# A post-norm attention and binary-weight FFN layer on 8 cores: last FFN quarter in two halves, second norm of the last part in threes, and several changes of order

## The chip, the cores and the metric

One Trainium2 chip, all 8 cores. Every core computes one batch element, with no exchange between cores. The metric is the device time in microseconds of the slowest core, the median of several runs.

## The reference

For each batch element x is [2048 positions, 4096 features], fp32. In short:

```
a   = attention(x)            # 32 query heads, 8 key/value heads of 128, rotary, causal, out @ wo.T
y   = layernorm(x + a)        # no gain, no bias, over the 4096 features, eps 1e-5
s_o = clip(mean_i |W[o,i]|, 1e-8)
f   = (y @ sign(W / s_o).T) * s_o * scale_param     # non-finite values replaced
out = layernorm(y + f)
```

The inputs and the output of the kernel are laid out feature first: 32 blocks of 128 features (partitions) by 2048 positions (columns).

## The kernel before

Everything is feature on partitions, positions on columns. Each engine has its own program, and the programs meet only through semaphores. The order of work is written out by hand in tables at the top of the file.

**Projections.** A tile is 32 accumulating matmuls (one for each block of 128 input features) into one PSUM bank. TILES lists them: 32 key tiles (512 columns), 64 value tiles (L345, 256 columns, x as the weights), then the query tiles (L350, 512 columns). Tiles before NTA = 144 are run by themselves, the other 80 beside the attention. While the value tiles and the first query tiles run, W is loaded in 64 units of 1 MB on SyncE's queue; ScalarE writes its signs as fp8 (L717), VectorE sums its absolute values (L585 to L592), and for each of 16 pairs of output blocks TensorE adds the sums over the partitions with two small matmuls (row_sums, L362, L363). RS_AT says after which tile: three tiles after the place of the last of the four units.

**Attention.** 640 steps (NP), four score blocks' worth each. In step p TensorE does scores(p) (L407 to L413), some four matmuls of the projection that is left (MM_TO, spread over SPAN = 605 steps), and products(p - 2) (L434 to L441); ScalarE does the exponentials (L760, L764), the copies out (L742) and the inverse denominators (L748, L750), GpSimd the causal masks (L1077), VectorE the sums for the denominators and the rotary of the projected queries (L559 to L576). SyncE runs a loop over the steps too: it spills the rotated queries at SPILL_AT, stores the attention output 6 steps after a group's end, loads the queries two groups ahead, and loads attention output (yb, 4096 and 3072 KB) into the memory of the first half of x. From step FILL0 = 614 on, two matmuls of the first output tiles are put into each step, 28 of tile 0 and 28 of tile 1; their weights (wob, 2 MB each) lie in the memory of the second half of x and are loaded when the last projection is done.

**Output projection and first norm.** 128 tiles t (L459), four banks in turn. VectorE adds x (L670), ScalarE squares (L808), GpSimd adds up value and square (L1117, L1120). statistics(j) is two fp32 matmuls with a matrix of 1/4096 that give mean and mean square in every partition (L512, L514); ScalarE and VectorE make the inverse deviation of them (inverse_std, variance). Statistics 0 and 1 come after tile 64 (STAT_C). Normalised pieces are rounded to bf16 into Y.

**FFN and second norm.** 128 tiles t = 32 q + o: quarter q of 512 positions, output block o, 32 matmuls (L538) with the signs (sgb, three buffers of two blocks each) as weights. VectorE scales and clips (L684), then clips and adds y (L688) into one of NZ2 = 37 blocks Z2; ScalarE squares (L826), GpSimd adds up (L1134, L1137). The statistics of quarter q come after the first tile of quarter q + 1 (STAT_D), and its 32 blocks are normalised among that quarter's tiles (L696, L698, NORM_AT) and stored by ScalarE's queue (L817). Quarter 3 has no quarter after it: after statistics(7) VectorE normalises 21 of its blocks (L705, L707, mean and inverse deviation read from PSUM) and SyncE stores them (L1022), GpSimd does 11 (L1142, L1144, from copies in SBUF) and ScalarE stores those (L836).

## Time and profile before

| what | us |
|---|---|
| median of three runs | 3771.33 |
| the three runs | 3765.96, 3771.33, 4026.32 |
| profiled execution, own time | 3762.49 |
| its span (slowest core, 6) | 3760.7 |
| spans of the 8 cores | 3745.9 to 3760.7 |
| TensorE busy on core 6 | 3636.8 (97%) |
| VectorE, ScalarE, GpSimd busy | 1834.6, 1188.2, 1083.1 |

The span is the time from the first to the last instruction of a core; the program's own time is 1.8 us longer. A busy TensorE is one with a matmul under way, its ends are modelled: the listed duration of a matmul (0.38 us) is longer than its spacing (0.216 us), as they overlap. L numbers are lines of the kernel before.

### The profile page before, as it was taken

What the parts mean: (1) busy time and instruction counts of PE and PEld (TensorE: products, weight loads), DVE (VectorE), ACT (ScalarE), POOL (GpSimd) and SP (SyncE); (2) the same over time, 40 slices, a digit from 0 to 9 for tenths busy, and PEclk for the clock granted to TensorE, in tenths of its full rate; (3) what the DMA queues carried; (4) which work ended last, traced back from release to release, by engine and by line L of the source; (5) the groups of instructions that cost most, each with busy time, mean ns of one, the idle gap of its engine ahead of it and who ended that gap; (6) DMA issues with size and microseconds to landing.
All of it is one profiled execution on the core that took longest, in us unless ns stands there. A gap on an engine that the chain in (4) does not pass through costs nothing.

```text
span 3760.7 us, 58159 instructions; the slowest of 8 cores (3745.9 to 3760.7 us)
## 1 busy us (share of the span) xinstructions
PE 3636.8 (97%) x18144; PEld 1768.7 (47%) x18144; DVE 1834.6 (49%) x2807; ACT 1188.2 (32%) x1563; POOL 1083.1 (29%) x1098
## 2 busy tenths in 40 slices
PE   5999999999999999999999999999999999999995
PEld 2448864444444444444434444444444444444442
DVE  0354568866777767777641110232222246556344
ACT  0003332216777777777650000111111011211100
POOL 2100000002333333333233333333333333333334
PEclk9999999999999999999999999999999999999997
DMA  9757987754655555554346444677873357677444
GB/s 164 122 105 196 219 236 217 208 138 78 112 101 113 109 113 105 116 113 84 128 155 216 168 143 153 199 232 225 235 216 116 118 169 241 209 234 235 150 158 136
DMA packets 256844, 609.92 MB, mean 162 GB/s; under 512 B 43296, under 2 KB 96544, under 8 KB 230688
## 3 DMA queue, kind: packets, MB, share of 16 engines
q1 hardware_dynamic: 178928, 410.34, 36.3%
q0 software_dynamic: 25344, 100.67, 17.4%
q10 hardware_dynamic: 52272, 95.18, 7.3%
q8 instruction: 154, 2.52, 0.3%
q14 instruction: 146, 1.20, 0.1%
HBM read 547.37 MB, written 192.94 MB: 197 GB/s over the span
## 4 chain that ended last, share of the span: by engine, by line
PE 92%; DMA 4%; DVE 1%; POOL 1%; issue 1%; ACT 0%; SPq 0%; POOLq 0%; DVEq 0%; ACTq 0%
PE ps_p L350 17%; PE ps_s L538 12%; PE ps_p L538 12%; PE ps_s L459 12%; PE ps_p L459 12%; PE ps_s L350 7%; PE ps_s L345 2%; DMA xtb<-xt 2%; PE ps_s L412 2%; PE ps_s L413 2%; PE ps_pv L439 2%; PE ps_pv L441 2%; PE ps_pv L350 2%; PE ps_den L350 2%; DMA str<-wf_s 2%; PE ps_pv L434 1%
## 5 line engine op out<-in xcount | busy, mean ns | idle before, releaser
L350 PE MATMUL ps_p<-xtb,str 128*128 128x512 bf16 x2880 | 729.3, 380 | 0.0
L764 ACT ACTIVATE pr<-ps_s 128x1024 bf16<-128x1024 f32 x384 | 391.8, 1021 | 183.7 <-PE ps_s L413 159.3
L538 PE MATMUL ps_p<-yb,sgb 128*128 128x512 bf16 x2048 | 447.9, 379 | 0.0
L538 PE MATMUL ps_s<-yb,sgb 128*128 128x512 bf16 x2048 | 447.2, 379 | 0.0
L350 PEld LDWEIGHTS ps_p<-xtb,str 128*128 128x128 bf16 x2880 | 277.3, 98 | 307.5 <-issue 3.2
L1134 POOL TENSOR_TENSOR s<-s,z 128x512 f32<-128x512 f32 x124 | 157.7, 1272 | 558.5 <-DVE z L688 558.5
L1077 POOL TENSOR_SCALAR_AFFINE_SELECT pr<-pr 128x512 bf16<-128x512 bf16 x256 | 172.2, 673 | 503.4 <-ACT pr L760 503.1
L538 PEld LDWEIGHTS ps_p<-yb,sgb 128*128 128x128 fp8e4 x2048 | 200.5, 98 | 242.9 <-issue 2.3
L538 PEld LDWEIGHTS ps_s<-yb,sgb 128*128 128x128 fp8e4 x2048 | 200.3, 98 | 241.7
L1117 POOL TENSOR_TENSOR s<-s,zt 128x512 f32<-128x512 f32 x124 | 157.5, 1270 | 538.8 <-DVE zt L670 538.8
L808 ACT ACTIVATE sq<-zt 128x512 f32<-128x512 f32 x128 | 80.7, 631 | 726.5 <-DVE zt L670 724.4
L350 PE MATMUL ps_s<-xtb,str 128*128 128x512 bf16 x1152 | 258.1, 381 | 39.3 <-DMA xtb<-xt 39.3
L826 ACT ACTIVATE sq<-z 128x512 f32<-128x512 f32 x128 | 80.6, 630 | 629.4 <-DVE z L688 629.4
L760 ACT ACTIVATE pr<-ps_s 128x1024 bf16<-128x1024 f32 (+1 forms) x256 | 202.5, 805 | 146.8 <-PE ps_s L409 124.2
L459 PE MATMUL ps_p<-yb,wob 128*128 128x512 bf16 x1024 | 228.2, 379 | 0.0
L670 DVE TENSOR_TENSOR zt<-ps_p,zt 128x512 f32<-128x512 f32 x64 | 44.3, 692 | 372.8 <-PE ps_p L459 288.3
L459 PE MATMUL ps_p<-b,wob 128*128 128x512 bf16 x1024 | 223.8, 379 | 0.0
L1087 POOL TENSOR_TENSOR at<-pvs,rec 128x512 bf16<-128x512 f32 x128 | 166.2, 1298 | 199.6 <-ACT rec L750 199.6
L459 PE MATMUL ps_s<-yb,wob 128*128 128x512 bf16 x1024 | 223.6, 379 | 0.0
L459 PE MATMUL ps_s<-b,wob 128*128 128x512 bf16 x1024 | 223.6, 379 | 0.0
L634 DVE TENSOR_TENSOR t<-pr 128x512 bf16<-128x512 bf16 (+1 forms) x320 | 141.3, 442 | 123.4 <-ACT pr L764 76.4
L670 DVE TENSOR_TENSOR zt<-ps_s,zt 128x512 f32<-128x512 f32 x64 | 44.3, 692 | 317.5 <-PE ps_s L459 313.9
(140 smaller groups left out, 5155.1 us busy)
## 6 DMA issues: line engine op xcount, KB each, us to landing
wob<-wo_scr SPq DMA_DIRECT2D x32, 2048.0 KB, 9.5
sgb<-sg_scr SPq DMA_DIRECT2D x64, 1024.0 KB, 7.0
wvb<-wf_s SPq DMA_DIRECT2D x40, 1024.0 KB, 7.3
str<-wq_s POOLq DMA_DIRECT2D x32, 1024.0 KB, 10.5
wo_scr<-wo_s POOLq DMA_DIRECT2D x64, 512.0 KB, 8.1
zt<-xt SPq DMA_DIRECT2D x128, 256.0 KB, 7.0
z_scr<-zt ACTq DMA_DIRECT2D x128, 256.0 KB, 5.3
zl<-z_scr SPq DMA_DIRECT2D x128, 256.0 KB, 7.1
```

What stands on the lines that cost most here:

```text
L350: mm = te.matmul(bank(BANK[n]), strip(slot)[:, c * 128:(c + 1) * 128], XT[st // 2][:, c * 1024 + (st % 2) * 512:c * 1024 + (st % 2 + 1) * ...
L459: mm = te.matmul(bank(RING[t % 4]), WO[k % 2][:, c * 256 + (o % 2) * 128:c * 256 + (o % 2) * 128 + 128], x_half(t)[:, c * 1024 + ch * 512: ...
L538: mm = te.matmul(bank(RING[t % 4]), SG[(t // 2) % 3][:, c * 256 + (o % 2) * 128:c * 256 + (o % 2) * 128 + 128], Y[:, (q % 2) * 16384 + c * ...
L634: ve.tensor_add(T1[:, c0:512], first, second).then_inc(padd, 1)
L670: ve.tensor_add(ZT[t % 4][:], bank(RING[t % 4]), ZT[t % 4][:]).then_inc(z_out, 1)
L760: sc.activation(pr[:].rearrange("p (b s) -> p b s", b=2)[:, :, c0:512], ps[:].rearrange("p (b s) -> p b s", b=2)[:, :, c0:512], AF.Exp, sc ...
L764: sc.activation(pr[:], ps[:], AF.Exp, scale=ISCALE).then_inc(exp_out, 1)
L808: sc.activation(SQ[t % 2][:], ZT[t % 4][:], AF.Square).then_inc(sq_out, 1)
L1077: gp.affine_select(view, view, pattern=[[-128, 2], [1, 256]], compare_op=ALU.is_ge, fill=0.0, base=0, channel_multiplier=-1).then_inc(sel_ ...
L1087: gp.tensor_tensor(AT[g % 3][:], PVS[g % 2][:], REC[g % 2][:], op=ALU.mult).then_inc(at_out, 1)
L1117: gp.tensor_tensor(s1, s1, ZT[t % 4][:], op=ALU.add).then_inc(acc_a, 1)
L1134: gp.tensor_tensor(s1, s1, z2[:], op=ALU.add).then_inc(acc2_a, 1)
```

## The change

Eleven edits in one diff.

1. The last FFN quarter is two halves of 256 columns: first all 32 blocks for columns 0 to 255, then all 32 for columns 256 to 511, in reversed order of the pairs of blocks, so that the four pairs of signs that are still in memory are used first and not loaded again. FT lists the 160 tiles. There are four sign buffers, not three.
2. Statistics and sums are made for each half (STATS gets column, width and banks; there are 9 sets, the last two 256 wide). The first half is normalised among the tiles of the second (NORM_AT for 4 parts, PARTS).
3. Only the last half (256 columns) is left for the end. VectorE takes 24 blocks in 8 instruction pairs of three blocks each: Z2 is one tensor now, z2_three is a view of three neighbouring slots, and mean and inverse deviation are read through a view that repeats them three times. GpSimd takes the last 8 blocks, one at a time.
4. SyncE stores three blocks with one DMA.
5. The stores of the second norm count on a ring of 24 semaphores in order of the blocks, and one more for the last ones.
6. The row sums p < 7 run seven tiles after the last unit, not three.
7. The last two query tiles are interleaved in halves of 16 matmuls. When both first halves are done, TensorE signals x_free, and SyncE loads the output weights then, at step XFREE_STEP + 1 = 598, not 606 behind the last projection.
8. FILL0 is 607, not 614. The fill of tile 0 waits for the rotary of query tile NT - 2 alone, that of tile 1 for NT - 1.
9. SyncE spills queries and stores attention output two steps later, and loads the first three query tiles at tile NTA - 5, not NTA - 3.
10. Statistics 0 and 1 come in the middle of output tile 65, not after tile 64.
11. The statistics of the first half of quarter 3 come after the first tile of its second half.

```diff
-    RS_AT.setdefault(UPOS[4 * _p + 3] + 3, []).append(_p)
+    RS_AT.setdefault(UPOS[4 * _p + 3] + (7 if _p < 7 else 3), []).append(_p)
...
+MM = [(NTA + m // IC, m % IC) for m in range(NM - 2 * IC)]
+for _c in (0, 16):
+    for _n in (NT - 2, NT - 1):
+        MM += [(_n, _c + k) for k in range(16)]
...
+XFREE_STEP = [p for p in range(NP) if MM_TO[p] >= NM - IC][0]
...
-FILL0 = 614
+FILL0 = 607
...
-STATS = [(0, (2, 3)), (1, (4, 5)), (0, (2, 3)), (0, (4, 5)), (1, (2, 3)), (0, (4, 5)), (0, (4, 5)), (0, (4, 5))]
+FT = [(q, o, 0, 512) for q in range(3) for o in range(32)]
+FT += [(3, o, 0, 256) for o in range(32)]
+FT += [(3, 2 * (15 - i) + k, 256, 256) for i in range(16) for k in range(2)]
+NFT = len(FT)
+
+SG_LOADS = [m for m in range(80) if not 64 <= m < 68]
+SG_PAIR = [FT[2 * m][1] // 2 for m in range(80)]
+SG_SLOT = [p % 4 for p in SG_PAIR]
...
+STATS = [(0, 512, (2, 3)), (512, 512, (4, 5)), (0, 512, (2, 3)), (0, 512, (4, 5)), (512, 512, (2, 3)),
+         (0, 512, (4, 5)), (0, 512, (4, 5)), (0, 256, (2, 3)), (256, 256, (4, 5))]
 STAT_C = {64: (0, 1)}
-STAT_D = {0: (2,), 32: (3,), 64: (4, 5), 96: (6,)}
+STAT_D = {0: (2,), 32: (3,), 64: (4, 5), 96: (6,), 128: (7,)}
...
-TAIL_P = [o for o in range(32) if o % 3 == 1]
-TAIL_V = [o for o in range(32) if o % 3 != 1]
+TAIL_V = [0, 3, 6, 9, 12, 15, 18, 21]
+TAIL_P = range(24, 32)
...
+    def z2_three(o):
+        k = (96 + o) % NZ2
+        return Z2A[:, k * 512:(k + 3) * 512].rearrange("p (o c) -> p o c", o=3)[:, :, 256:512]
+
+    def three_times(row):
+        return row.unsqueeze(1).broadcast_to([128, 3, 256])
...
+                if t - 1 in STAT_C:
+                    wo_part(t, 0, 16)
+                    for j in STAT_C[t - 1]:
+                        statistics(j)
+                    wo_part(t, 16, IC)
...
             for k, o in enumerate(TAIL_V):
-                z2 = Z2[(96 + o) % NZ2]
-                ve.tensor_tensor(z2[:], z2[:], mean_of(7), op=ALU.subtract).then_inc(nrm_ta, 1)
+                ve.tensor_tensor(z2_three(o), z2_three(o), three_times(mean_of(8)), op=ALU.subtract).then_inc(nrm_ta, 1)
                 ve.wait_ge(nrm_ta, k + 1)
-                ve.tensor_tensor(z2[:], z2[:], rstd_of(7), op=ALU.mult).then_inc(nrm_tb, 1)
+                ve.tensor_tensor(z2_three(o), z2_three(o), three_times(rstd_of(8)), op=ALU.mult).then_inc(nrm_tb, 1)
...
-            for p in range(NP + 8):
-                if p in SPILL_AT:
-                    spill(SPILL_AT[p])
-                if p - 6 in END_AT:
-                    g = END_AT[p - 6]
+            for p in range(NP + 9):
+                if p - 2 in SPILL_AT:
+                    spill(SPILL_AT[p - 2])
+                if p - 8 in END_AT:
+                    g = END_AT[p - 8]
...
-                if p == SPAN + 1:
-                    sy.wait_ge(proj_mm, NT)
+                if p == XFREE_STEP + 1:
+                    sy.wait_ge(x_free, 1)
...
+                sy.dma_start(out=o_out[o:o + 3, :, 3 * 512 + 256:4 * 512].rearrange("o p s -> p o s"),
+                             in_=z2_three(o)).then_inc(st_last, 16)
```

## Rows read from the trace of the kernel before

**Rows 1.** The cores: span and mean granted clock of TensorE.

```profile
core 1: 3757.9 us, clock 0.988
...
core 4: 3757.0 us, clock 0.989
...
core 6: 3760.7 us, clock 0.990
```

**Rows 2.** TensorE's waits, core 6: line, releaser: total us, times, longest.

```profile
PE ps_p L362 <- DVE absp L592: 8.8, 1, 8.8
PE ps_s L412 <- DMA qt<-q_scr: 4.9, 1, 4.9
```

**Rows 3.** The same on cores 1 and 4.

```profile
PE ps_s L512 <- POOL s L1120: 2.2, 1, 2.2
PE ps_p L362 <- DVE absp L592: 2.0, 1, 2.0
...
PE ps_p L362 <- DVE absp L592: 3.0, 2, 2.6
```

**Rows 4.** Stretches of core 6: busy us by engine, clock, DMA share, GB/s.

```profile
400.00:450.00 50.00, 41.22 (x363) 36.33 (x362) 24.78 (x13) 15.04 (x17) 0.00 (x0) 0.90 0.90 223
3080.00:3300.00 220.00, 220.00 (x1013) 99.75 (x1012) 127.17 (x191) 43.03 (x69) 77.52 (x64) 1.00 0.73 223
3503.00:3713.00 210.00, 207.57 (x962) 93.94 (x960) 85.18 (x125) 19.39 (x31) 75.29 (x61) 1.00 0.42 141
3722.00:3751.00 29.00, 0.00 (x0) 0.00 (x0) 26.81 (x42) 0.19 (x1) 27.03 (x22) 0.51 0.82 268
```

**Rows 5.** The chain that ended last: start us, length us, what.

```profile
300.08 13.97 PE ps_s L345 x128
...
3487.85 6.91 PE ps_p L538 x32
3496.47 6.91 PE ps_p L538 x32
```

**Rows 6.** Timeline of the end: start us, length us, instructions.

```profile
3696.60 13.98 PE L538 MATMUL ps_s<-yb,sgb 128*128 128x512 bf16 x64
...
3715.32 1.56 PE L512 MATMUL ps_pv<-s,oned 128*128 128x512 f32 x2 [4.75 <-POOL s L1137]
...
3716.68 1.91 PE L514 MATMUL ps_den<-s,oned 128*128 128x512 f32 x2
...
3721.74 0.69 DVE L705 TENSOR_TENSOR z<-z,ps_pv 128x512 f32<-128x512 f32 x1 [1.61 <-ACT ps_den L788]
...
3747.54 1.27 POOL L1144 TENSOR_TENSOR z<-z,tr 128x512 f32<-128x512 f32 x1
...
3750.33 0.69 DVE L707 TENSOR_TENSOR z<-z,ps_den 128x512 f32<-128x512 f32 x1
```

**Rows 7.** Groups by line and form: count, busy us, mean ns, idle before.

```profile
L538 PEld LDWEIGHTS ps_p<-yb,sgb 128*128 128x128 fp8e4 x2048 | 200.5, 98 | 242.9 <-issue 2.3
...
L592 DVE TENSOR_TENSOR absp<-absp,red 128x256 f32<-128x256 f32 x48 | 20.4, 425 | 5.0
```

**Rows 8.** DMA: two queues (packets, MB, share) and one kind of issue (KB, us).

```profile
q10 hardware_dynamic: 4519, 8.24, 10.2%
...
q1 hardware_dynamic: 18704, 18.92, 16.1%
...
wob<-wo_scr SPq DMA_DIRECT2D x2, 2048.0 KB, 10.4
```

**Rows 9.** Stretches of core 6 near the attention's end.

```profile
1889.00:1903.00 14.00, 8.75 (x41) 3.15 (x40) 9.47 (x17) 11.74 (x16) 6.47 (x7) 1.00 0.69 264
1933.00:1940.00 7.00, 6.96 (x35) 3.07 (x34) 4.63 (x10) 5.83 (x8) 2.24 (x3) 1.00 0.60 171
```

**Rows 10.** Timeline of VectorE and TensorE near the attention's end.

```profile
1869.16 0.69 DVE L576 TENSOR_TENSOR pesp<-tmp,ps_p 128x512 bf16<-128x512 f32 x1
...
1890.46 0.38 PE L412 MATMUL ps_s<-qt,kt 128*128 128x512 bf16 x1 [0.31 <-ACT pr L760]
```

## What I expect of the change, and why

> **What bounds the kernel now.** I read four views, in this order. The table of cores first, because the time is that of the slowest core: core 6 ends at 3760.7 us, the page's own core, and others lie several us below it [rows 1]. Then the page's busy times: TensorE is busy in 97% of the span, so only the other 3% and the rate of the matmuls themselves can be won. Then the waits of TensorE, to see where that idle time lies: apart from the first loads of x, which the change doesn't touch, 8.8 us for a partial sum of the row sums, and 4.9 us for a query tile [rows 2]. The chain shows that from 1944 us on nothing stands between the matmuls but the statistics: a tile of 32 matmuls with 512 columns takes 6.91 us, and around the statistics of quarter 1 the next tile starts 8.62 us after the one before it (3487.85 to 3496.47), 1.71 us more than its own 6.91 [rows 5]. Last the timeline of the end: TensorE's last two tiles start at 3696.60 and end at 3710.58, and the span ends at 3760.7. Those 50 us have no matmul but four for the statistics. They are 11.2 us from there to the first normalising instruction (3721.74), 29.3 us of VectorE to its last one (3750.33 + 0.69 = 3751.0), GpSimd's last pair ending beside it (the last but one ends at 3747.54 + 1.27, a pair takes 2.6: 3751.4), and 9.3 us in which the last stores land and the program closes [rows 6]. That tail is what the change mainly shortens.
>
> **The change part by part.** Baseline is the profiled execution, 3762.49 us, 1.8 us more than its span.
>
> *The tail after the last matmul.* Of quarter 3 only 256 columns are left to sum and normalise. From matmul end to first normalise: VectorE's scale and add (the latter 0.69, as all its fp32 work on 512 columns), GpSimd's two additions of 1.27, TensorE's statistics from 3715.32 on (two matmuls take 1.56 us, four 3.27), then Square, variance, Ln and Exp, all before 3721.74 [rows 6]. With 256 columns a 128x256 fp32 instruction of VectorE costs 0.425 us against 0.69 with 512 [rows 6, 7], so 0.27 us less each (which is 256 elements at 0.96 per ns), three times: 0.8. GpSimd has no such fp32 row of 256; bounds are 1.27 (no gain) and 0.64 (exactly half). I take 0.67, as 512 columns cost 2.5 ns each, far more than any engine's start here, so that nearly all of it goes by the element: 1.2 gained for the two. The statistics halve: 1.6 gained, at the clock they have now (two take 1.56 us where 1.71 is what four cost between tiles [rows 5], so TensorE, idle for 4.7 us before, is slower here). Square, Ln and Exp lose about 0.2 each: 0.6. That is 4.2 us: first normalise 7.0 us after the last matmul.
>
> Then VectorE has 8 threes in place of 21 blocks. Today's pair takes (3751.02 - 3721.74)/21 = 1.39 us [rows 6]; the three has 768 elements per instruction in place of 512, 256/0.96 = 0.27 us more each, so 1.92 us a pair, 15.4 us for 8, from 29.3. No row shows VectorE reading a row of PSUM three times over with a step of zero. Bounds: 1.28 us an instruction if each block is paid like one of its own (3 x 0.425), 5 us more in all; and nothing saved below 0.96, as the per-element rate of all rows is the same. I take 0.96. GpSimd has 8 blocks of half width: 8 x 2 x 0.70 = 11.2 us, started 0.7 us later, so it isn't last; at 1.27 it would be (21 us) and would cost 6 us. Removed: 29.3 - 15.4 = 13.9, GpSimd's surplus of 0.4 gone as well. The last store is 384 KB with rows of 1 KB where it was 256 KB with rows of 2 KB; for half as many bytes again in twice as dear rows I add 0.5.
>
> Are the stores then the limit? Today 32 x 256 KB leave in 29 us at a DMA share of 0.82 [rows 4]. What a row costs: in quarter 3 the 4519 packets of 1.8 KB of ScalarE's queue took 10.2% of 16 engines in 215 us, 77.6 ns each [rows 8]. In 1000 to 1400 us SyncE's queue moved 18704 packets of 1.0 KB in 16.1% of 400 us, 55.1 ns each [rows 8]. 4096 rows of 1 KB on 16 engines are then 14.1 us, less than the 15.4 of VectorE; but today's tail pays 0.82 x 16 x 29 / 4096 = 93 ns a row, 20% above quarter 3; with that it is 16.9, and the end moves by 1.5 us. I put 0.5 on it. Tail in all: 4.2 + 13.9 + 0.4 - 1.0 = **17.5 us gained**, bounds 12 and 20.
>
> The Trainium skill (DMA: Bandwidth & Descriptors, "Why small descriptors are slow (HBM only)") gives a packet about 3 cycles on top of one per 32 bytes, which makes 1 KB rows only some 5% dearer per byte than 2 KB rows; by that the stores of the tail would be an estimated 10.4 us of the engines and never the limit. The rows above say 42% dearer, and the measurement decides.
>
> *The last quarter in two halves.* 1024 matmuls of 512 columns become 2048 of 256. The value projection has such: 128 take 13.97 us, 109.1 ns each, against 215.8 ns for 512 (6.906/32, of the 6.91) [rows 5]. 2 x 109.1 - 215.8 = 2.4 ns, times 1024 = **2.5 us lost**. Bounds: 0, and what the first rival says. One more set of statistics costs half of 1.71, 0.9, plus an edge: **1.0 us lost**. It waits for the sums of tile 127, finished about 3 us after that tile's last matmul, with 3.5 us of tile 128 in front: cover of 0.5 us; if it is gone, 0 to 1 us.
>
> What else must fit in 3.49 us per half tile: VectorE 0.48 + 0.43 + 1.38 = 2.3 us in the first half, GpSimd 1.4, ScalarE under 1.5. All hidden; the slack is over 1 us each. DMA: per tile today 0.42 of 16 x 6.91 us [rows 4] = 46.4 us of engine time; a half tile needs the same signs, half of zt in 1 KB rows (7.0 for 9.9) and, in the first half, the whole 256 KB store: 43.5 us of 55.8, share 0.78. Quarter 1 ran at 0.73 [rows 4]. The signs are asked for three pairs, 21 us, ahead and have to land in less than that; at 0.73 no tile of quarter 1 waited for any. Cost 0, and the fourth rival if that cover is gone. The four loads left out are a gain nobody waits for.
>
> *Row sums four tiles later (p < 7).* Core 6 waits 8.8 us at L362, and the 50 us around it ran at a granted clock of 0.90 [rows 2, 4]: 10 us. Cores 4 and 1 wait 3.0 and 2.0 us [rows 3]. Four tiles of values are 4 x 3.49 = 14 us, more than any of these. But the time is the slowest core's: core 6 would come to 3750, core 4 to 3754.0, core 1 (which also loses 2.2 us at the statistics, L512, moved behind 16 matmuls now) to 3753.7 [rows 1, 3]. So 3760.7 - 3754.0 = **7 us gained**, not 10. VectorE now waits in its own queue for TensorE up to four tiles later; behind it stand the sign sums, whose next load comes every two tiles, so at most one is held by a tile. Bounds 0 and 10.
>
> *End of the attention.* The last two query tiles are interleaved, so that half of x is free at step 597 (not 604) and the output weights are loaded then; the 56 filling matmuls start at step 607, not 614. Around steps 605 to 613, which have no projection and no fill, TensorE is busy in 8.75 of 14 us [rows 9]; the 14 matmuls that move there (14 x 0.216 = 3.0 us) vanish in the 5.2 us that are idle, which are waits for ScalarE, GpSimd and VectorE. They come out of steps 635 to 641, where TensorE is busy in 6.96 of 7 us, and ScalarE in 5.83 [rows 9]. There the next bound is ScalarE's, 17% lower, which over some 9 us is 1.5; the latency from the last scores to the last denominators, so far partly covered by the fill, isn't shortened. **1.5 us gained**, bounds 3 gained and 3 lost. Two covers are thin. The bank of tile 223 is asked for in step 593, some 1870.1 now, counted back from step 606 by the steps' scores; the rotary that frees it ends at 1869.16 + 0.69 = 1869.85 [rows 10]: 0.2 us. And the weights, 4 MB, stand ahead of the query tile that step 606 needs: asked for in step 597, nine steps of 1.5 us before, some 1877.3; each half landed 10.4 us (median) after its issue [rows 8], and the second later than the first, so 12 to 13 us, up to 1890.3, against 1890.46 when that step begins [rows 10]. The 4.9 us that a query tile waits for today stay: it stands behind 7 MB of attention output on the same queue, whatever order SyncE has around it. Spills and stores two steps later, and the first queries two tiles earlier, cost and give nothing: their buffers aren't waited for.
>
> Sum: 17.5 + 7 + 1.5 - 2.5 - 1.0 = 22.5 us. 3762.5 - 22.5 = 3740 for the profile. Of the three timed runs 4026.32 lies 7% above the other two; those and the profile have their middle at 3766, the median shown is 3771.33. I forecast 3766 - 22.5 = 3743.5 and, as the median of runs sits above the profile, **3745 us**.
>
> **The rivals.**
> *Narrow matmuls bare their weight loads (slower).* A load takes 98 ns (2048 of them 200.5 us) [rows 7], hidden beside 215.8 ns of matmul; beside half of that only 10 ns are left, and any unevenness bares it. Fully bared it is 2048 x 98 = 200 us, half bared 100 us: 3845. It makes the kernel slower than before from 11 ns per matmul (22.5 us). Against it: the value projection runs at 109.1 ns [rows 5], though with bf16 weights where the signs are fp8. 2%. The Trainium skill (TensorE: Matmul & The Clock Gate, "Back-to-back issue gap") speaks against the halves too: its sustained spacing, 81 ns at 128 columns and 131 at 512, makes a column dearer the narrower the matmul, though the 215.8 ns of the trace are not its 131.
> *The row-sum wait moves instead of going.* The loads of the sign units run at a DMA share of 0.9 there, and a stall gave them time to catch up; then the slowest core keeps its 7 us, or another core has its own: 3752. 20%.
> *The tail gains less:* threes priced as three instructions, or GpSimd's 256 columns as 512: 5 us, 3750. 13%.
> *Slots or signs come late in half A of quarter 3.* A store's landing has 3 tiles less 2.5 us, 8 us, where it has twice that now; over 8 us every third tile slips, 10 us and more: 3757. 5%.
> *The change doesn't move the end*, as TensorE's early waits on x vary by more than all of it: 3766. 3%.
>
> **How the numbers follow.** Forecast 57%, with its own range 3738 to 3751. The range for 8 in 10 takes in the second and third rival and the bounds, 3733 to 3764. 2% are 75 us, about what a measurement of this kernel can tell from no change; only the first rival crosses it: faster 0.01, same 0.96, slower 0.03.
>
> **What would show it.** The distance from TensorE's last tile to the span's end: 32.5 us where it is 50. The three at 0.96 us. Tiles of quarter 3 every 3.49 us. No wait at L362 on any core. A new wait at the query tile of step 606 or at bank 7 would show the thin covers gone. Wrong by a lot: tiles of quarter 3 over 3.6 us, or a slowest core that waits somewhere new.

## The result, and the profile after

| what | before | after |
|---|---|---|
| median | 3769.98 us (6 runs) | 3752.02 us (6 runs) |
| runs of after that the ratio uses | | 3747.53, 3748.05, 3751.12, 3752.92, 3755.78 |
| profiled execution | 3762.49 | 3747.53 |
| its span, slowest core (6 in both) | 3760.7 | 3746.0 |
| spans of the 8 cores | 3745.9 to 3760.7 | 3734.8 to 3746.0 |

The ratio of the runs is 0.9956, with an interval of 0.9944 to 0.9967: the change gains 0.44%, 16.6 us. That is within 2% of no change, and less than the 22.5 us that I had added up; the profile came out 7.5 us above my 3740. Disturbed runs (here one of after, at 4133.92 us, and two of before) are in the medians but in no ratio, and where too few others are left a kernel below has its one or two times in place of a ratio.

The page's busy times of the kernel after:

```profile
span 3746.0 us, 61093 instructions; the slowest of 8 cores (3734.8 to 3746.0 us)
...
PE 3641.6 (97%) x19172; PEld 1870.4 (50%) x19172; DVE 1858.2 (50%) x2910; ACT 1194.4 (32%) x1598; POOL 1079.1 (29%) x1156
```

TensorE is still busy in 97%, but its waits are other ones. The view of waits of core 6 after, to set beside [rows 2]:

```profile
PE ps_s L461 <- DMA qt<-q_scr: 13.4, 2, 9.9
PE ps_pv L565 <- POOL s L1202: 4.4, 2, 3.1
```

L461 is the line of scores that was L412, L565 that of the statistics that was L512. The wait of 8.8 us for the row sums is gone, here and on every core. The wait for a query tile has grown from 4.9 us in one to 13.4 us in two. Cores 1 and 4 [rows 3] have the same, in that order:

```profile
PE ps_s L461 <- DMA qt<-q_scr: 13.1, 2, 9.3
...
PE ps_s L461 <- DMA qt<-q_scr: 10.2, 2, 8.1
```

**Where the time went, core 6.** I cut the span at four points that both traces have. The forecast is the prediction's, with its 10 us for this core's row sums:

| from | to | before | after | change | forecast |
|---|---|---|---|---|---|
| first value tile | first scores | 575.2 | 564.5 | -10.7 | -10 on this core |
| first scores | last denominators | 1088.0 | 1098.0 | +10.0 | -1.5 |
| last denominators | last matmul of a tile | 1768.4 | 1775.0 | +6.6 | +3.5 |
| last matmul of a tile | end | 50.1 | 29.3 | -20.8 | -17.5 |

So the row sums give 10.7 us, the attention takes 10.0 of them back (8.5 of it as waits for query tiles, 13.4 us where it had 4.9), and what is left is what the FFN and the tail give. The stretches of core 6 after, for [rows 4] and [rows 9]: busy us of PE, PEld, DVE, ACT, POOL, then granted clock, DMA share, GB/s.

```profile
400.00:450.00 50.00, 50.00 (x461) 44.85 (x460) 25.74 (x12) 16.60 (x19) 0.00 (x0) 1.00 0.95 230
...
3496.00:3604.00 108.00, 108.00 (x992) 96.80 (x991) 67.28 (x123) 14.32 (x33) 43.05 (x62) 1.00 0.77 232
3608.00:3714.00 106.00, 106.00 (x971) 94.91 (x970) 50.48 (x122) 13.66 (x33) 41.77 (x60) 1.00 0.60 195
3724.00:3741.00 17.00, 0.00 (x0) 0.00 (x0) 14.49 (x16) 0.08 (x1) 11.34 (x16) 0.50 0.71 238
1822.00:1851.00 29.00, 19.07 (x97) 9.02 (x96) 15.23 (x30) 14.33 (x20) 7.80 (x9) 0.92 0.91 289
1936.00:1950.00 14.00, 10.86 (x43) 4.39 (x44) 4.98 (x12) 4.81 (x7) 3.90 (x4) 0.88 0.33 103
```

From 400 to 450 us TensorE is busy throughout at clock 1.00, where it had 41.22 us at 0.90. The halves of quarter 3 run without an idle moment. The row from 1822 us is the attention output's load: TensorE is busy in 19 of 29 us.

**The new waits.** SyncE's queue on core 6 after (start, length of issue, and how many issues are merged in the line):

```profile
1822.12 0.37 SPq L1000 DMA_DIRECT2D yb<-at_scr  x1
1822.69 5.10 SPq L1005 DMA_DIRECT2D yb<-at_scr  x1
...
1840.39 1.94 SPq L931 DMA_DIRECT2D qt<-q_scr  x3
...
1873.90 0.80 SPq L1011 DMA_DIRECT2D wob<-wo_scr  x2
...
1876.60 10.26 SPq L931 DMA_DIRECT2D qt<-q_scr  x3
```

and TensorE's timeline around them, with the idle time before an instruction in brackets, beside [rows 10]:

```profile
1850.92 0.58 PE L461 MATMUL ps_s<-qt,kt 128*128 128x512 bf16 x1 [9.93 <-DMA qt<-q_scr]
...
1890.28 0.38 PE L461 MATMUL ps_s<-qt,kt 128*128 128x512 bf16 x1 [3.45 <-DMA qt<-q_scr]
```

The first wait is for a tile behind the 7 MB of attention output, the second for one behind the 4 MB of weights that are now loaded eight steps earlier. The landings (issues, KB each, median us from issue to landing) were 14.5 and 22.0 us for the two attention loads before, and 7.9 and 12.9 us for the two halves of the weights; after they are:

```profile
yb<-at_scr SPq DMA_DIRECT2D x1, 4096.0 KB, 18.1
yb<-at_scr SPq DMA_DIRECT2D x1, 3072.0 KB, 27.0
...
wob<-wo_scr SPq DMA_DIRECT2D x2, 2048.0 KB, 12.3
```

The 12.3 us are the middle of the weights' two, 9.5 and 15.1 us.

**The FFN.** The chain after, around the extra statistics and in the halves, for [rows 5]:

```profile
3492.27 1.27 POOL s L1202
3493.79 1.10 PE ps_pv L565 x2
...
3499.24 6.99 PE ps_s L595 x64
...
3604.04 3.49 PE ps_p L595 x32
3608.40 3.49 PE ps_p L595 x32
```

A tile of 32 narrow matmuls takes 3.49 us; across the new statistics the next tile starts 4.36 us after the last one, 0.87 more than a tile. But the statistics of quarter 2, at 3493.79, now wait for GpSimd's sum: the first two lines are links of the chain, in the place of TensorE.

**The tail.** The timeline of the end after, for [rows 6]; the last two tiles start at 3709.71 by the chain and take 7.00 us, so the last matmul ends at 3716.7:

```profile
3719.82 0.92 PE L565 MATMUL ps_pv<-s,oned 128*128 128x256 f32 x2 [3.13 <-POOL s L1202]
...
3723.85 0.95 DVE L761 TENSOR_TENSOR z_<-z_,ps_pv 128x768 f32<-128x768 f32 x1 [1.18 <-ACT ps_den L845]
3724.28 0.73 POOL L1206 TENSOR_TENSOR z_<-z_,tm 128x256 f32<-128x256 f32 x1 [4.72 <-ACT tr L847]
...
3736.05 0.72 POOL L1208 TENSOR_TENSOR z_<-z_,tr 128x256 f32<-128x256 f32 x1
...
3738.37 0.95 DVE L763 TENSOR_TENSOR z_<-z_,ps_den 128x768 f32<-128x768 f32 x1
```

First normalise 7.1 us after the last matmul, VectorE to 3739.32, the end at 3746.0.

### The profile page after: what moved, and what is told of

Same layout as the page of the kernel before. It is cut to its first block, busy times and chain, and to the rows that moved or that the text cites. A ratio compares the mean times of both kernels' runs of the same rounds, so it can differ in the third digit from the quotient of the medians.

```text
span 3746.0 us, 61093 instructions; the slowest of 8 cores (3734.8 to 3746.0 us)
## 1 busy us (share of the span) xinstructions
PE 3641.6 (97%) x19172; PEld 1870.4 (50%) x19172; DVE 1858.2 (50%) x2910; ACT 1194.4 (32%) x1598; POOL 1079.1 (29%) x1156
## 4 chain that ended last, share of the span: by engine, by line
PE 94%; DMA 3%; DVE 1%; SPq 0%; POOL 0%; issue 0%; ACT 0%; DVEq 0%; ACTq 0%; POOLq 0%
PE ps_p L397 17%; PE ps_s L595 12%; PE ps_s L508 12%; PE ps_p L595 12%; PE ps_p L508 12%; PE ps_s L397 7%; PE ps_s L392 3%; PE ps_s L461 2%; PE ps_s L462 2%; PE ps_pv L488 2%; PE ps_pv L490 2%; DMA xtb<-xt 2%; PE ps_pv L397 2%; PE ps_den L397 2%; PE ps_pv L483 1%; PE ps_s L456 1%
## 5 line engine op out<-in xcount | busy, mean ns | idle before, releaser
L595 PE MATMUL ps_p<-yb,sgb 128*128 128x512 bf16 (+1 forms) x2560 | 450.7, 336 | 0.0
L595 PE MATMUL ps_s<-yb,sgb 128*128 128x512 bf16 (+1 forms) x2560 | 449.8, 336 | 0.0
L595 PEld LDWEIGHTS ps_p<-yb,sgb 128*128 128x128 fp8e4 x2560 | 250.8, 98 | 194.4 <-issue 2.3
L595 PEld LDWEIGHTS ps_s<-yb,sgb 128*128 128x128 fp8e4 x2560 | 250.2, 98 | 193.1
L1199 POOL TENSOR_TENSOR s<-s,z_ 128x512 f32<-128x512 f32 (+1 forms) x155 | 163.5, 1055 | 550.9 <-DVE z_ L746 550.9
L890 ACT ACTIVATE sq<-z_ 128x512 f32<-128x512 f32 (+1 forms) x160 | 87.1, 545 | 624.0 <-DVE z_ L746 574.9
## 6 DMA issues: line engine op xcount, KB each, us to landing
str<-wq_s POOLq DMA_DIRECT2D x32, 1024.0 KB, 12.4
```

The source lines that it names most:

```text
L595: mm = te.matmul(bank(RING[t % 4])[:, 0:w], SG[SG_SLOT[m]][:, c * 256 + (o % 2) * 128:c * 256 + (o % 2) * 128 + 128], Y[:, (q % 2) * 16384 ...
L1199: gp.tensor_tensor(s1, s1, z2, op=ALU.add).then_inc(acc2_a, 1)
```

## The experiments

All start from the changed kernel. One execution has eight cores with their own waits, so I read each run by means over its eight cores, which tell more than its one time. Segments in us, the last one from the last statistics; "spread" is that of the moment of the first scores over the cores, each core's time counted from its own first instruction; waits are those for a query tile, behind the attention output (first) and behind the weights (second), as means over the eight cores if nothing else is said. singles and after_again are after over again up to the tail, and show how far executions of the same work differ: attention 1093.3 to 1094.8, first wait 8.7 to 9.4, spread 4.7 to 10.4.

| kernel | value tiles | attention | to last statistics | end | first wait | second | spread | time or ratio to before |
|---|---|---|---|---|---|---|---|---|
| before | 568.2 | 1090.8 | 1774.6 | 44.8 | 7.3 | none | 17.3 | 1 |
| after | 564.5 | 1094.6 | 1777.9 | 25.5 | 9.2 | 3.1 | 4.7 | 0.9956 |
| ffn_only | 566.7 | 1090.8 | 1776.7 | 25.4 | 7.2 | none | 12.4 | 0.9951 |
| undo_wo_early | 564.4 | 1092.8 | 1776.9 | 25.4 | 8.7 | none | 7.3 | 0.9936 |
| undo_sp_order | 564.4 | 1093.3 | 1777.9 | 25.7 | 8.1 | 2.7 | 6.8 | 3744.14 us |
| undo_rs | 568.5 | 1090.8 | 1779.2 | 25.7 | 7.0 | 1.9 | 16 | 3749.85 us |
| yb_later | 564.5 | 1083.1 | 1777.5 | 25.7 | 0.6 | 2.6 | 7.4 | 3736.6 us |
| wo_split | 564.5 | 1093.2 | 1777.4 | 25.8 | 9.5 | none | 6.6 | 3746.31 us |
| all_three | 564.5 | 1082.1 | 1776.8 | 25.4 | up to 2.6, on 4 cores | none | 5.1 | 3733.98, 3735.72 us |
| singles | 564.5 | 1093.3 | 1778.0 | 28.3 | 8.7 | 2.6 | 10.4 | 3753.45 us |
| final | 564.5 | 1080.3 | 1775.8 | 25.4 | none | none | 7.4 | 0.9905 |
| all_three_again | 564.5 | 1081.5 | 1776.3 | 25.4 | up to 2.7, on 2 cores | none | 10.3 | 0.991 |
| after_again | 564.5 | 1094.8 | 1778.6 | 25.7 | 9.4 | 3.3 | 8.1 | 0.9957 |
| balance | 564.4 | 1080.6 | 1776.5 | 23.8 | none | none | 6.0 | 0.9906 |

**ffn_only.** Only the tail and the FFN halves; everything ahead of the FFN as it was.

```diff
-    RS_AT.setdefault(UPOS[4 * _p + 3] + (7 if _p < 7 else 3), []).append(_p)
+    RS_AT.setdefault(UPOS[4 * _p + 3] + 3, []).append(_p)
...
-FILL0 = 607
+FILL0 = 614
...
-                if p == XFREE_STEP + 1:
-                    sy.wait_ge(x_free, 1)
+                if p == SPAN + 1:
+                    sy.wait_ge(proj_mm, NT)
```

(and the plain order of the last query tiles, SyncE's old steps, statistics 0 and 1 after tile 64)

> The changed kernel with the row sums, the interleaved last query tiles with the early weight load and fill, the two steps of delay in SyncE's loop and the place of statistics 0 and 1 all put back: only the FFN and tail part of the change is left. My theory after the two traces: that part gives all of the gain (tail minus 19 us, FFN plus 3), and the rest of the change gives about nothing, since 4 us won at the row sums are lost at query tiles. Then this runs within 3 us of the changed kernel, 15 to 18 us under the kernel before (ratio 0.9955 to 0.996). Rival, that of my prediction: the early edits are worth 8 us of the slowest core; then this is 8 us slower than the changed kernel, ratio 0.998.

Ratio 0.9951 (0.9932 to 0.9969), as good as the whole change. The five edits ahead of the FFN together give nothing that the ratios show.

**undo_wo_early.** The last query tiles in plain order, weights at SPAN + 1, FILL0 614.

```diff
-for _c in (0, 16):
-    for _n in (NT - 2, NT - 1):
-        MM += [(_n, _c + k) for k in range(16)]
+MM = [(NTA + m // IC, m % IC) for m in range(NM)]
```

> The changed kernel with the last two query tiles one after the other, the output weights loaded at step 606 and the fill from step 614. If the 4 MB of weights ahead of a query tile cause the second wait for a query tile (2 to 4.5 us on every core of the changed kernel), it is gone, only the wait behind the attention output stays, and the segment from first scores to last denominators is 2 to 4 us shorter, the time 2 to 4 us lower than the changed kernel. Rival: early fill wins 1.5 us for itself and the wait comes from the spills' new order; then the wait stays and the time rises by 1 to 2 us.

The second wait is gone on every core, as the theory said, and the rival's longer time didn't come. The attention is 1.8 us shorter in the mean than in after, but only 0.5 shorter than in singles, where 2 to 4 us were expected; ratio 0.9936 (0.9915 to 0.9957), with an interval that overlaps that of after. So the wait is shown to come from the early load. That load and fill together cost more than they give is not shown; a gain from them isn't seen either.

**undo_sp_order.** SyncE's spills, stores and first query loads back at their old steps (p, p - 6, NTA - 3).

> The changed kernel with spills, attention stores and the first query loads back where they were in SyncE's loop. The wait for the query tile behind the attention output grew from 7.3 to 9.2 us, mean of the cores. Theory: the order has no part in it, the cores now come to that load closer together and share the memory's rate; the wait stays at 8 to 10 us, mean. Rival: the order made it, and the wait goes back to about 7 us.

First wait 8.1 where after has 9.2, after_again 9.4 and singles 8.7, so it did not go back to 7: SyncE's order is worth about 1 us at most, with one execution to show it.

**undo_rs.** Row sums three tiles after the last unit again.

```diff
-    RS_AT.setdefault(UPOS[4 * _p + 3] + (7 if _p < 7 else 3), []).append(_p)
+    RS_AT.setdefault(UPOS[4 * _p + 3] + 3, []).append(_p)
```

> The changed kernel with all row sums three tiles after their unit. Theory: waits of 2 to 9 us at the row sums come back on some four of the eight cores, the cores spread over 10 us or more again when they load the attention output, and the mean wait for the query tile behind it falls from 9.2 towards 7.3 us; the latest core waits least. Rival: the row sums and that wait have nothing to do with each other; it stays at 9 us.

The view of waits of core 6 in this kernel has the wait for row sums in its old size, and the two for query tiles:

```profile
PE ps_p L411 <- DVE absp L649: 9.1, 2, 8.3
PE ps_s L461 <- DMA qt<-q_scr: 7.5, 2, 5.7
```

Six cores wait 0.6 to 9.1 us at the row sums; the cores are 16 us apart at their first scores, and their first waits for a query tile average 7.0 us, not 9.2. The attention takes 1090.8 us, as before: what the row sums gain in the mean of the value tiles (4.0 us) is what the attention loses (3.8 us), and that is more than the 1.5 us by which executions of the same work differ. So the early wait, which holds some cores and not others, goes with a cheaper wait at the later load that every core makes.

**yb_later.** The second load of attention output, 3 MB, seven steps later.

```diff
-                if p == max(H1_STEP + 2, PB[112] + 8):
+                if p == H1_STEP + 9:
```

> The changed kernel with only the second load of attention output seven steps later. Theory: 4 MB are left ahead of the query tile, which land 14 to 18 us after their issue, 16 to 19 us before it is needed, so the first wait (9.2 us, mean) goes to 0 to 2 us; the second, behind the weights (3 us), stays. Rival, shared memory rate: 4 us and more stay.

The attention is 11.5 us shorter. The first wait is gone on four cores and 0.6 to 2.7 us on the other four, 0.6 in the mean where it was 9.2; the second, behind the weights, stays at 1.4 to 4.0 us, 2.6 in the mean. Core 4 has the longest of both:

```profile
1840.53 0.38 PE L461 MATMUL ps_s<-qt,kt 128*128 128x512 bf16 x1 [2.74 <-DMA qt<-q_scr]
...
1879.40 0.58 PE L461 MATMUL ps_s<-qt,kt 128*128 128x512 bf16 x1 [3.97 <-DMA qt<-q_scr]
```

So the first wait is that of a query tile behind two large loads on the same queue, and spacing them takes nearly all of it away.

**wo_split.** The second half of the weights is loaded at FILL0.

```diff
-                    for k in range(2):
-                        sy.dma_start(out=WO[k][:], in_=d_wo[k]).then_inc(ld_wo[k], 16)
+                    sy.dma_start(out=WO[0][:], in_=d_wo[0]).then_inc(ld_wo[0], 16)
+                if p == FILL0:
+                    sy.dma_start(out=WO[1][:], in_=d_wo[1]).then_inc(ld_wo[1], 16)
```

> The changed kernel with only the second 2 MB of output weights loaded at step 607 and not 598. Theory: the second wait for a query tile (3 us, mean) goes, the first stays at 8 to 10 us; first scores to last denominators 1091 to 1092 us where it is 1094.6. Rival: the early fill itself costs; then the segment stays over 1093 us.

The second wait goes on all cores, but the attention, at 1093.2 us, is 1.4 us shorter than in after and not the 3.1 of the wait, and no shorter than with the fill at its old place (1092.8): the rival's condition, over 1093. Where the fill's gain goes can be seen beside undo_wo_early, which has neither the wait nor the early fill. Core 6, first wo_split, then undo_wo_early:

```profile
1875.00:1905.00 30.00, 27.21 (x131) 11.96 (x131) 20.15 (x42) 23.34 (x32) 9.93 (x12) 1.00 0.52 181
1925.00:1960.00 35.00, 30.71 (x139) 13.28 (x143) 11.88 (x24) 13.75 (x19) 13.89 (x15) 1.00 0.42 122
```

```profile
1875.00:1905.00 30.00, 25.18 (x115) 10.61 (x115) 20.06 (x42) 23.85 (x32) 9.27 (x12) 0.94 0.51 184
1925.00:1960.00 35.00, 33.20 (x154) 14.96 (x157) 11.10 (x25) 12.38 (x17) 11.81 (x13) 1.00 0.57 152
```

TensorE does 2.0 us more where the fill now lies, and 2.5 us less around the attention's end. The means over the eight cores are 2.4 more and 2.7 less. In the last steps of wo_split TensorE waits 1.10 us for ScalarE's exponentials, 0.99 for GpSimd's masks and 1.19 for VectorE's sums, and in undo_wo_early the first two are filled. So the early fill moves idle time from one place to the other.

**all_three.** yb_later, wo_split, and statistics(6) in the middle of FFN tile 97 instead of after tile 96.

```diff
                 for c in range(IC):
+                    if c == 16 and t == 97:
+                        statistics(6)
...
```

> The changed kernel with three moves: the second load of attention output (3 MB) seven steps later, behind two query tiles; the second 2 MB of output weights at step 607 and not with the first 2 MB; statistics 6 in the middle of tile 97 and not after tile 96. Theory: both waits for query tiles (12.2 us, mean) go, the first scores to last denominators take 1094.6 - 12 = 1083 us, FFN 1.3 us less; slowest core 13 us and more under the changed kernel, ratio to the kernel before 0.992. Rival: the query tile waits because the memory is busy, not because it stands behind the load; then a good part of the 9 us stays, or the wait turns up at the first fill, where the second load is needed.

Its two times are 3733.98 and 3735.72 us. The wait at the statistics of quarter 2 is gone (L565 now has one wait of 3.1 us, that of the tail), and the segment to the last statistics is 1.1 us shorter. Query tiles are still waited for on four cores, 2.6, 2.6, 2.5 and 0.3 us.

**singles.** VectorE's 24 blocks of the tail as 24 pairs of 256 columns instead of 8 of 768.

```diff
-                ve.tensor_tensor(z2_three(o), z2_three(o), three_times(mean_of(8)), op=ALU.subtract).then_inc(nrm_ta, 1)
+                ve.tensor_tensor(z2_part(4, k), z2_part(4, k), mean_of(8), op=ALU.subtract).then_inc(nrm_ta, 1)
...
```

> The changed kernel with VectorE's tail work in 24 single blocks, the stores still in threes. A three measures 0.95 us and a pair of threes 1.92. Theory: the fixed part of an instruction is 0.16 us, paid 32 times more: a single costs 0.43, a pair 0.87 to 0.9 with its wait, 21 us for 24, the tail from the last statistics to the end 25.5 + 6 = 31 us. Rival: reading a row of PSUM three times over costs extra, so singles lose only 3 us or less.

A pair takes 0.86 us, 24 of them 20.65 where the threes need 15.47: 5.2 us. The end moved by 2.8 only, half of what I expected and what the rival had; but not for the rival's reason, as VectorE's own work did grow by the 5.2 us and the threes pay nothing extra for the repeated row. GpSimd's and VectorE's last instructions on this kernel's slowest core, and its span:

```profile
3739.35 0.73 POOL L1208 TENSOR_TENSOR z_<-z_,tr 128x256 f32<-128x256 f32 x1
...
3747.39 0.42 DVE L763 TENSOR_TENSOR z_<-z_,ps_den 128x256 f32<-128x256 f32 x1
```

```profile
core 2: 3751.9 us, clock 0.991
```

The end came 4.1 us after VectorE's last instruction. Before it had come 9.2 us after GpSimd's (3751.45 to 3760.7) and in after again 9.2 us after it (3736.77 to 3746.0), though VectorE ended 2.5 us later than GpSimd there. That fits two ends that race: GpSimd's last work plus 9.2, and VectorE's plus 4 and a bit. In after GpSimd's wins by about 2.4 us, so that of the 5.2 us that singles add only 2.8 show.

**final.** all_three, with the attention output in three loads of 2, 2 and 3 MB, at steps 576, 581 and 587.

```diff
-                    sy.dma_start(out=Y[:, 0:16 * 1024].rearrange("p (c s) -> p c s", c=16),
-                                 in_=d_at[0:16, :, 0:1024].rearrange("c p s -> p c s")).then_inc(ld_b[0], 16)
-                if p == max(H1_STEP + 2, PB[112] + 8):
+                    sy.dma_start(out=Y[:, 0:8 * 1024].rearrange("p (c s) -> p c s", c=8),
+                                 in_=d_at[0:8, :, 0:1024].rearrange("c p s -> p c s")).then_inc(ld_b[0], 16)
+                if p == H1_STEP + 7:
+                    sy.dma_start(out=Y[:, 8 * 1024:16 * 1024].rearrange("p (c s) -> p c s", c=8),
+                                 in_=d_at[8:16, :, 0:1024].rearrange("c p s -> p c s")).then_inc(ld_b[0], 16)
+                if p == H1_STEP + 13:
```

(and before the first fill TensorE waits for both of the first two loads)

> The changed kernel with the loads of attention output in 2 MB, 2 MB and 3 MB, each behind a query tile (steps 576, 581, 587), the second output weights at step 607 and statistics 6 in the middle of tile 97. Theory: the last wait for a query tile, 2.5 us on four of eight cores with 4 MB ahead of it, goes too; first scores to last denominators 1081 to 1082 us; the time 0 to 2 us below the kernel with three moves, 16 us below the changed kernel, ratio to the kernel before 0.991. Rival: that rest is not the load but the rotated queries' own way through memory; then it stays.

**all_three_again** ran beside it, unchanged:

> The kernel with three moves once more, beside the others on one chip: ratio to the kernel before 0.9915 to 0.9925, query waits as in its first run (0 to 3 us).

and **after_again**, the changed kernel once more:

> The changed kernel as it stands, on the same chip: ratio to the kernel before 0.9956 within 0.001. Theory: both query waits again on every core, 8 to 10 and 2 to 4 us; if the first is due to shared memory rate and not to chance, it is again about 9 us, mean.

final: no query tile is waited for on any core, ratio 0.9905 (0.989 to 0.992), runs of 3729.43 to 3736.71 us. all_three_again: 0.991 (0.9893 to 0.9926), waits of 2.7 and 1.0 us on two cores; the two ratios can't be told apart. after_again: 0.9957 (0.994 to 0.9973), first wait 9.4 us, attention 1094.8: the picture of after repeats. In final the stretch that had lost 10 of 29 us on core 6 is full:

```profile
1822.00:1851.00 29.00, 28.84 (x143) 13.89 (x145) 19.66 (x39) 21.41 (x29) 9.61 (x12) 1.00 0.89 227
```

**balance.** final, with one of GpSimd's eight tail blocks moved to VectorE, as a single pair with its own store: a test of the two ends.

```diff
-TAIL_P = range(24, 32)
+TAIL_P = range(25, 32)
```

> The last kernel (three loads of attention output, split weights, moved statistics), and in the tail one block more for VectorE (8 threes and a single block) and one less for GpSimd (7). In the kernel before and in the changed one the span ends 9.2 us after GpSimd's last instruction on the cores looked at, though in the changed one VectorE works 2.5 us longer; with single blocks it ends 4.4 us after VectorE's last. Theory: the end is the later of GpSimd's last plus 9.2 and VectorE's last plus 4.4; GpSimd now ends 1.6 us sooner, VectorE 0.9 later, so the tail from the last statistics to the end is 25.4 - 1.4 = 24.0 us on every core. Rival: VectorE and its last store set the end; then it is 26.3 us.

The slowest core's last instructions and its span:

```profile
3715.91 0.73 POOL L1220 TENSOR_TENSOR z_<-z_,tr 128x256 f32<-128x256 f32 x1
...
3721.18 0.42 DVE L769 TENSOR_TENSOR z_<-z_,ps_den 128x256 f32<-128x256 f32 x1
```

```profile
core 7: 3725.9 us, clock 0.993
```

3716.64 + 9.3 and 3721.60 + 4.3 both give 3725.9: VectorE has more work and the last segment is 1.6 us shorter, 23.8 us, near the theory's 24.0 and not the rival's 26.3. On all eight cores the end is 9.2 us behind GpSimd's last instruction, as in before and after. In the time (0.9906) that can't be told from final. Both kernels are about 36 us under before and 19 under after.

## Why the prediction was right and wrong

**The row sums: right on their place, wrong on what they are worth.** The waits are gone on every core, and core 6 needs 10.7 us less from its first value tile to its first scores. The step priced this at 7 us of the time, because the next cores took over. No gain in the time can be seen: ffn_only, without this and the other early edits, has the same ratio, and in undo_rs, without this one alone, the mean of the cores' spans is within 1 us of that of after. The mean of the cores gains 3.7 us and the attention gives 3.8 back, on core 6 10.7 and 10.0. Whether the edit is worth its 3.7 us in final, where the later waits are gone, was not tried.

A reading in this step was wrong as well. It took the 2.2 us that core 1 waits at L512 for those of statistics 0 and 1, which the change moves. In the timeline of that core the wait is elsewhere:

```profile
2371.43 1.02 PE L512 MATMUL ps_s<-s,oned 128*128 128x512 f32 x2
...
2819.63 1.17 PE L512 MATMUL ps_s<-s,oned 128*128 128x512 f32 x2 [2.23 <-POOL s L1120]
```

Statistics 0 and 1 stand at 2371 us and wait for nothing. The wait is at statistics 2, after the first tile of the FFN, which no edit moves. No core of after has it, but core 6 of after_again has 1.4 us and core 2 of singles 3.3 at the same place.

**The end of the attention: the step that failed.** I put 1.5 us gained, and wrote that "the 4.9 us that a query tile waits for today stay". On core 6 they became 9.9, and a second wait of 3.5 us came. The 4.9 were the least of any core: the eight waited 4.9 to 9.7 us before, 7.3 in the mean, and core 6, held at the row sums, came to that load last. Three things were in the step:

- *The thin cover of the weights was gone.* I had reckoned a landing of up to 1890.3 against 1890.46. The weights were asked for at 1873.90, and step 606's tile came through at 1890.28 after a wait of 3.45 us: TensorE wanted it at 1886.8. All cores waited, 3.05 us in the mean. From the weights' issue to the time of need it was 12.9 us, near my 13.2. But the second half of the weights, asked for 0.4 us behind the first, landed after 15.1 us, at 1889.4, where before it had taken 12.9; and the query tile came another 0.9 us later, 16.4 us after the first issue. I had 12 to 13 for the weights and nothing for what stands behind them. Even at before's landing, 13.3 us after the first issue, the cover was gone. wo_split and undo_wo_early show this cause: either takes the wait away.
- *The first wait grew.* Its cause, the place behind 7 MB on one queue, is shown by yb_later and final. Why it grew is not shown by a run of its own. On core 6 the DMA rate during the load fell from 329 GB/s (before, 1830 to 1855 us) to 289 (1822 to 1851 us), and the landing of the second part rose from 22.0 to 27.0 us. Over the eight cores that landing rose less, from 23.8 to 25.8 us in the mean, which is the 1.9 us by which the mean wait grew. Over the kernels the mean wait goes with the spread of the cores, 7.0 to 7.3 us where they are 12 to 17 us apart (before, ffn_only, undo_rs) and 8.1 to 9.5 where they are 5 to 10 apart, but within these two groups no order is seen. The traces show a closer tie, between neighbours. Take the cores in pairs, 0 and 1, 2 and 3, 4 and 5, 6 and 7, in the nine kernels that have this load as after has it, and compare the distance between the two issues of the first 4 MB with the mean first wait of the two:

| distance in a pair, us | pairs | mean first wait, us |
|---|---|---|
| under 3 | 6 | 9.9 (9.7 to 10.2) |
| 3 to 5 | 14 | 8.9 (8.2 to 9.6) |
| 5 to 8 | 7 | 8.1 (7.7 to 8.7) |
| over 8 | 9 | 6.7 (5.4 to 7.8) |

  The correlation is -0.94, and no other way to pair the eight cores gives as strong a one. Cores 6 and 7 are the clearest case: before they issue the load 16.0 us apart and wait 4.9 and 5.8 us; in after they issue it 3.9 us apart and wait 9.9 and 8.1. So, as far as this shows, what the row sums' wait gave was distance to the neighbour, and taking the wait away took the distance away. That fits two neighbours that share one memory rate. But it is an association: each core's time is counted from its own start, and a run that shifts one core alone was not made.
- *The early fill wins nothing.* I had 3.0 us of matmuls vanish into idle time and 1.5 of them lost again at ScalarE's bound. wo_split, which keeps them without the wait, ends the attention no sooner than undo_wo_early does: TensorE does 2.4 us more early and 2.7 us less around steps 635 to 641. Those steps take their time for ScalarE, GpSimd and VectorE whether the fill is among them or not, so the 1.5 us came out as nothing.

At the attention's end the clock is lower as well: 0.88 from 1936 to 1950 us, with TensorE busy in 10.86 us; before it was 1.00 and 12.86. The 2.0 us of busy time are missing before 1942 us, in the last steps of the attention. Behind them the output tiles go on without a gap, but the first eight matmuls run at the lower of the two clock levels, 1.2 GHz (the granted clock from 1942 to 1950 us is 0.80):

```profile
1942.01 3.46 PE L508 MATMUL ps_p<-yb,wob 128*128 128x512 bf16 x8
1945.30 7.93 PE L508 MATMUL ps_s<-yb,wob 128*128 128x512 bf16 x36
```

They take 3.29 us where eight of 0.216 take 1.73: 1.6 us, which belong to the third segment.

**The narrow matmuls: right.** 64 in 6.99 us are 109.2 ns, and two of them 2.6 ns more than one of 215.8, 2.6 us in all, with DMA at a share of 0.77 where I had 0.78. 109.2 ns are 262 cycles of 2.4 GHz. The Trainium skill (TensorE: Matmul & The Clock Gate, "Back-to-back issue gap") gives N/2.4 + 2.5 ns for a lone matmul, which is 109.2 at 256 and 215.8 at 512 columns; the trace agrees with that formula in a dense stream, and not with its sustained 131 ns at 512.

**The extra statistics: 0.87 us as forecast, and one wait overlooked.** I looked at the cover of the new statistics (it held: 0.87 us is their own time). The same halves shortened the cover of the old ones: the sums of tile 95, with 512 columns, have only 3.49 us of tile 96 in front of them, and TensorE waits 1.26 us on every core. all_three puts the statistics behind 16 matmuls more and it is gone. 2.6 + 0.87 + 1.26, with the 1.6 of the clock, are 6.3 of the 6.6 us on core 6.

**The tail: right mechanism, 20.8 us instead of 17.5.** First normalise 7.1 us after the last matmul (7.0), VectorE 15.47 us (15.4), a three 0.95 us: a row of PSUM read three times over costs what its elements cost, the lower bound. GpSimd's 256 columns take 0.73 us, over my 0.67. Mis-sized was the closing: I kept 9.3 us behind VectorE's end and added 1.0 for the stores, and together they were 6.7. The 9.2 us belong to GpSimd's end; before, both engines ended within 0.4 us of each other, and I took the wrong one.

The stores aren't the limit. In the tail some 4096 rows of 1 KB took 0.71 x 16 x 17 us, about 47 ns each, half of the 93 ns of a 2 KB row before. My 42% per byte was the ratio of two stretches with different work, and doesn't hold here. The Trainium skill (DMA: Bandwidth & Descriptors, "Why small descriptors are slow (HBM only)") gives 3 cycles a packet, by which I had estimated 5%; these rows are nearer to that than to mine.

**The rivals.** "The row-sum wait moves instead of going" gives 3752, which is the median. But by its mechanism it is not what happened: no core of after waits for row sums, and core 6 has no idle moment there with the DMA engines at a share of 0.95. The time reappeared 1400 us later, to a queue that I had written off as unchanged. The others were off: no bare weight loads, no late slots, a tail that gained more, and an end that did move, clear of the ratio's interval.

**How the time came out near.** The time is 7 us above the forecast and inside its range, in part by luck. On core 6 the row sums and the attention gave 0.7 us where 8.5 were in the sum, 7.8 too few; the FFN cost 3.1 us more than forecast; and the tail gave 3.3 more, from a closing that I had put on the wrong engine.

## What to carry to other kernels

Taking a wait away from the slowest core paid nothing here while a later wait held every core: follow the cores to the next large transfer that all of them make, see how near its neighbour each core then comes to it, and price its wait anew, on every core and not on the slowest alone. Look up where in the timeline a wait lies before it is credited to an edit. A small load that is needed soon must not stand on the same queue behind one of several MB; split the large one and put the small ones between. When tiles are made smaller, check the cover of everything that hangs on the last large tile too, not only of what is new.

## What the runs showed of the hardware

The program's end came 9.2 to 9.3 us after GpSimd's last instruction, or 4.1 to 4.4 after VectorE's, whichever was later, in before, after, singles and balance. The first is not the last store's landing, since in after no packet moves in the last 4 us; in singles, where VectorE's end decides, packets move up to some 2 us before the end. Which part of the closing takes GpSimd's 9 us, the runs don't show. The second part of the attention output landed after 25.8 us in the mean in after, 23.8 before, and the query tile behind it was waited for 9.9 us where the two cores of a pair (0 and 1, 2 and 3, and so on) issued the load within 3 us of each other, 6.7 us where they did so over 8 us apart; whether the distance is the cause is not shown by a run of its own. TensorE's granted clock on core 6 was 0.88 from 1889 to 1903 us, right after the second wait, and 0.88 from 1936 to 1950 us, in and behind last steps of the attention that left TensorE idle at times; it had been 1.00 in both stretches before. With the waits gone, in final, it was 1.00 from 1822 to 1851 us where after had 0.92.
